# Sign masks of four instead of three units in seven on ScalarE, in the counting stage of a four-layer graph network

**Trace summary.** The page is one execution under the profiler, slowest core; times in us unless marked ns, Lnnn a source line. Parts: engine busy times, 40 slices in busy tenths (PEclk is TensorE's granted clock), DMA queues, the critical chain, the costliest instruction groups (busy, mean ns, idle before and its releaser), DMA issues.

```text
span 14210.1 us, 349666 instructions
## 1 busy us (share of the span) xinstructions
PE 10696.0 (75%) x110544; PEld 9484.2 (67%) x110545; DVE 8449.5 (59%) x17797; ACT 5033.3 (35%) x16099; POOL 8334.9 (59%) x7913
## 2 busy tenths in 40 slices
PE   5277767799899986998576777866777777777775
PEld 5255555677777766887455555655777777777775
DVE  9777777899999998999211111023444444444443
ACT  0155555688888876998000000001101110111111
POOL 0144444567677675888655553005777777777774
PEclk8699999999999998999899999985555555555555
DMA  9711111244444441111999999972222222222225
GB/s 361 106 34 34 34 34 34 77 153 156 148 158 153 155 146 45 33 32 38 336 388 374 386 387 379 405 284 77 76 76 76 75 76 76 76 75 76 76 76 52
DMA packets 2067669, 2073.05 MB, mean 146 GB/s; under 512 B 1358023, under 2 KB 1599305, under 8 KB 2057164
## 3 DMA queue, kind: packets, MB, share of 16 engines
q1 hardware_dynamic: 1494492, 759.83, 19.7%
q10 hardware_dynamic: 359536, 973.13, 17.8%
q0 software_dynamic: 212992, 332.69, 8.9%
HBM read 1453.81 MB, written 610.89 MB: 145 GB/s over the span
## 4 chain that ended last, share of the span: by engine, by line
PE 23%; DMA 22%; DVE 17%; issue 14%; POOL 13%; DVEq 5%; SPq 5%; ACT 1%; ACTq 1%; POOLq 0%
DMA area<-countfile 16%; POOL area L909 13%; PE bank L1039 5%; PE bank L1023 3%; DVE area L1955 3%; DVEq L1681 3%; PE bank L1041 3%; PE bank L1175 2%; DMA area<-fileA 2%; DVE area L1688 2%; PE bank L1120 2%; DMA area<-table,area 2%; PE bank L1077 2%; PE bank L1158 2%; SPq L608 2%
## 5 line engine op out<-in xcount | busy, mean ns | idle before, releaser
L790 POOL DMA_INDIRECT fileA<-area,posS x3328 | 4354.6, 1308 | 1274.6 <-issue 928.0
L909 POOL DMA_INDIRECT area<-table,area x3328 | 3364.9, 1011 | 1974.1 <-DMA area<-fileA 1009.5
L1120 PE MATMUL bank<-area 128*128 128x128 f16 x28812 | 1968.7, 220 | 776.9 <-DMA area<-countfile 684.3
L1120 PEld LDWEIGHTS bank<-area 128*128 128x128 f16 x28812 | 1623.7, 98 | 1121.9 <-DMA area<-countfile 1053.7
L1175 PE MATMUL bank<-area 128*128 x6656 | 1526.2, 424 | 1094.3 <-DVE area L2112 1093.0
L1175 PEld LDWEIGHTS bank<-area 128*128 128x128 f32 x6656 | 1450.1, 330 | 1158.9 <-issue 1158.9
L1039 PE MATMUL bank<-area 128*128 128x261 f16 x9604 | 1931.6, 279 | 19.6 <-DVE area L1764 10.3
L1329 ACT COPY area<-bank 128x512 f32<-128x512 f32 x832 | 447.1, 589 | 4005.8 <-PE bank L1165 4005.8
L1041 PE MATMUL bank<-area 128*128 128x131 f16 x9604 | 1791.3, 223 | 0.0
L784 POOL COPY posS<-area 128x8 int32 x416 | 188.5, 453 | 2509.2 <-DMA area<-fileB 2508.9
L2101 DVE TENSOR_TENSOR area<-area 128x512 f32<-128x512 f32 x416 | 292.8, 704 | 2106.9 <-DMA area<-table,area 2106.9
(11 more groups left out here) (289 smaller groups left out, 19086.2 us busy)
## 6 DMA issues: line engine op xcount, KB each, us to landing
area<-countfile ACTq DMA_DIRECT2D x2058, 448.0 KB
countfile<-area SPq DMA_DIRECT2D x686, 448.0 KB
fileA<-area SPq DMA_DIRECT2D x64, 1742.0 KB, 40.9
area<-fileA SPq DMA_DIRECT2D x416, 268.0 KB
area<-in_edge_attr SPq DMA_DIRECT2D x1664, 64.0 KB
fileA<-area,posS POOLq DMA_INDIRECT x3328
area<-table,area POOLq DMA_INDIRECT x3328
recB<-fileB SPq DMA_DIRECT2D x1664, 7.0 KB
```

The lines of the kernel that those rows point to most:

```text
L790: pool.indirect_dma_start(fileA, bass.IndirectOffsetOnAxis(ap=posS[:, r, t:t + 1], axis=0), rowA[:, r, t, :], None).then_inc(s_scA[r], 16)
L909: pool.indirect_dma_start(gat[:, q, t, :], None, table[LAST], bass.IndirectOffsetOnAxis(ap=rec[:, q, t, A_IDX:A_IDX + 1].bitcast(I32), axi ...
L1120: mm = nc.tensor.matmul(bank[2 * par + h][:, 0:XW], cring[:, k % RINGC, j, h * P:h * P + P], X2[p % 2][:, a, :, :].rearrange("p k f -> p ( ...
```

**Starting point.**

- time, median of 3 runs: 14278.38 us (14267.38 to 14279.55)
- time of the profiled execution: 14211.62 us
- its span: 14210.1 us
- busy PE, DVE, ACT, POOL, of the span: 75%, 59%, 35%, 59%
- first and last mask on ScalarE (L1251): 2742.5 us, 5301.6 us
- masks on ScalarE: 1050

**Reference program.**

```python
h = jnp.maximum(_layernorm(x, axis=-1), 0.0)
s_i = h @ w_i
s_j = h @ w_j
e = jax.nn.leaky_relu(s_i[dst] + s_j[src], 0.01)      # with self loops appended
e_exp = jnp.exp(e - e_max[dst])
alpha = e_exp / segment_sum(e_exp, dst)[dst]
out = relu(segment_sum(alpha[:, None] * h[src], dst))
x = x + out
```

**Modification.** ScalarE makes the masks of units 0, 2, 4 and 6 of each chunk instead of 1, 3 and 5. The lines that read `BY_ACT` stay as they are: ScalarE issues one more instruction per chunk, and VectorE's compare-and-multiply becomes a minimum in four units of seven instead of three.

```diff
     UNIT = 2.0 ** 13
     STEEP = 2.0 ** 66
-    BY_ACT = (1, 3, 5)
+    BY_ACT = (0, 2, 4, 6)
     KB = NBLK + 1
```

**Estimate beforehand.** VectorE (6.75 us) and ScalarE (6.80 us) level bound the build's chunk; with 0.28 us on top, 7.08 us, 0.28 us less over 343 chunks: 96 us, less a fifth about 75 us, so 14,203 us, range 14,155 to 14,285 us.

**Effect.** New time over old: 1.0034, so close to no change.

The kernel with the change takes 14325.92 us (median, 14312.84 to 14334.44), the one before 14278.88 us in the same runs: 1.0034 times as long, 95% interval 1.0023 to 1.0045. The change makes it slower by about 47 us. The profiled execution has a span of 14315.4 us. By the first and the last count copy of ScalarE the build takes 2602.9 us (2767.1 to 5370.0 us) instead of 2560.4 us (2741.9 to 5302.3 us): 42.5 us of the loss lie in it. The spans of the two profiled executions differ by more, 105 us; the other 63 us lie ahead of the build and behind it.

The account below looks back on a forecast made before the run.

Parts of the forecast that it names:

- VectorE set the pace: In the build, VectorE busy 96% is the pacing engine; cheaper instructions take 0.33 us per chunk off it, to 6.75 us.
- the floor of a chunk: In an average build chunk of 7.36 us, ScalarE rises to about 6.80 us, level with VectorE; no chunk goes below that.
- today's 0.28 us of overhead: Part of an average chunk outside the busiest engine's work, kept on top of 6.80 us, giving 7.08 us.
- the closing of a strip would give the gain: Saving must come from chunks where VectorE closes a strip and ScalarE waits; in ordinary chunks the gain is doubtful.
- The slower case: ScalarE wins nothing back at closings; ordinary chunks go from 6.59 to about 6.8 us, kernel about 14,340 us; slower: chance 0.12.

**Why the change made the kernel slower where a gain was forecast.**

In this part a unit is one table of edge counts: TensorE counts it into one of two PSUM banks, ScalarE copies it out (in masked units it first makes the mask), VectorE compares and multiplies or, with a mask, takes the minimum. Seven units are a chunk, 14 chunks a strip; VectorE closes a strip in chunk 0 of the next. An ordinary chunk is one away from the passage between strips and from chunks 5 and 6, where ScalarE waits for the DMA queue that stores the counts.

**The main cause.** In the ordinary chunk ScalarE's fourth mask takes back all that VectorE saves, and VectorE is no longer behind the other engines, so that their waits, which used to run in part while VectorE still had work, are paid in full. With VectorE's cheaper instructions alone (ScalarE still making three masks) the kernel was 84 us faster than before, 14189.2 against 14272.7 us; with ScalarE's four masks alone (VectorE issuing the old instructions) it was 80 us slower, 14353.2 us; both together are 47 us slower, 14325.9 against 14278.9 us. The halves do not add up: beside the cheaper instructions the fourth mask costs 131 us (the 84 and the 47), not 80, since it lengthens the ordinary chunk from about 6.3 to 6.61 us there, and from 6.59 only to 6.67 us beside the old instructions.

**Right: VectorE set the pace, and its saving was real.** The prediction took 0.33 us per chunk off VectorE. An ordinary chunk took 6.59 us, VectorE's work without a gap; with VectorE's cheaper instructions alone it took 6.27 to 6.37 us. TensorE is the next bound there, at 0.90 to 0.91 us per unit.

**Wrong: the floor of a chunk was worked out from busy shares.** The prediction added 0.72 us of mask to ScalarE's busy 6.08 us, got a floor of 6.80 us beside VectorE's 6.75 us, put today's 0.28 us of overhead on top of it, and so came to 0.28 us gained in each of 343 chunks. This is the step that failed. 7.36 us was an average over ordinary chunks of 6.59 us and over the passages between strips, and an ordinary chunk had no 0.28 us to keep: it could gain only what the handoff of the count tables from TensorE to ScalarE allows. They pass through two banks (that these are the reason is read from the code, no run gave them more). A plain unit next to a masked one lets ScalarE keep TensorE's pace, 1.79 to 1.82 us for the two; a second mask right behind the first takes 1.20 us for one unit, and TensorE waits. Units 0, 2, 4, 6 have one such pair, unit 6 and the next chunk's unit 0. The ordinary chunk came to 6.61 us: the pace went over from VectorE to ScalarE and TensorE, and nothing was gained. Four masks at units 1, 3, 4, 5, with two such pairs and the same work, gave 6.89 us and a kernel 76 us slower than before; three at 0, 3, 6, with one pair, gave 6.67 us and a kernel 50 us slower than three at 1, 3, 5. Without the row sums, which make ScalarE's copies shorter, four masks gave 6.42 us.

**Wrong: the closing of a strip would give the gain.** The prediction put the saving where VectorE closes a strip and ScalarE waits. That stretch went from 15.57 to 15.62 us. VectorE's cheaper instructions alone brought 0.72 us there, ScalarE's four masks alone cost 0.71 us: units 0 and 6, at which VectorE waits for ScalarE around the closing, now had a mask in front of the count copy. With three masks at 0, 3, 6 it was 0.35 us longer than before, with four at 1, 3, 4, 5 it was 0.14 us shorter.

**Where the 47 us come from: the lost lead.** As long as VectorE was the slowest, ScalarE and TensorE ran ahead of it, and part of their waits passed while VectorE still had units to work off. The waits in the build before, 2800 to 5250 us (in total, times, longest; L1253 is ScalarE's count copy, L1251 its mask, L1764 VectorE's minimum, L1767 its compare-and-multiply, L1023 TensorE's counting):

```profile
DVE area L1767 <- ACT area L1253: 69.7, 57, 2.0
...
ACT area L1253 <- DMA countfile<-area: 30.6, 31, 2.2
PE bank L1023 <- issue: 24.9, 10, 2.7
...
PE bank L1023 <- ACT area L1253: 8.0, 14, 1.2
...
DVE area L1764 <- ACT area L1253: 1.3, 3, 0.6
```

and after:

```profile
DVE area L1764 <- ACT area L1253: 179.7, 292, 2.9
...
PE bank L1023 <- issue: 30.9, 10, 3.2
PE bank L1023 <- ACT area L1253: 30.0, 32, 2.7
ACT area L1251 <- DMA countfile<-area: 21.8, 20, 2.6
```

ScalarE waits no longer for the count store than before, 21.8 against 30.6 us, and TensorE stalls on issue about as long. But VectorE now waits for ScalarE 179.7 us instead of 71.0. About 52 us of that are 205 waits of some 0.25 us, which the ordinary chunk leaves it now that its own work is shorter; the other 87 waits make 128 us. One wait of 0.69 us for the count store in the kernel before, ScalarE's row and then VectorE's rows at that time:

```profile
4132.59 0.60 ACT L1253 ACTIVATE area<-bank 128x512 f16<-128x512 f32 x1 [0.69 <-DMA countfile<-area]
```

```profile
4132.43 0.42 DVE L1764 TENSOR_TENSOR area<-area 128x512 f16<-128x512 bf16 x1
4132.76 1.41 DVE L1767 SCALAR_TENSOR_TENSOR area<-area,nsj 128x512 f16<-128x512 f32 x2
4134.09 1.09 DVE L1746 TENSOR_TENSOR area<-area,lo_b 128x1792 bf16<-128x1792 bf16 x1
```

and one of the same length after the change:

```profile
4918.65 0.72 ACT L1251 ACTIVATE area<-area,cntf 128x512 bf16<-128x512 f32 x1 [0.69 <-DMA countfile<-area]
```

```profile
4918.60 0.41 DVE L1764 TENSOR_TENSOR area<-area 128x512 f16<-128x512 bf16 x1
4920.07 0.43 DVE L1764 TENSOR_TENSOR area<-area 128x512 f16<-128x512 bf16 x1 [1.05 <-ACT area L1253]
```

Before, VectorE still had units to work off and did not stop; after, it stood for 1.05 us. So it goes with all of them: of the 31 waits before, 14 reached VectorE, which stood 9.5 us behind them; of the 20 after, all did, and it stood 28.9 us. The lead is lost wherever VectorE is no longer the slowest, and not through the fourth mask only: chunks 5 and 6 together took 0.53 us more than two ordinary ones before, 1.36 us after the change, about 1.6 us with VectorE's cheaper instructions alone and about 1.4 us with ScalarE's four masks alone.

Of the 1.82 us that a strip grew, 0.87 lie in chunks 5 and 6, where ScalarE waits for the count store. With the loads that block that queue moved to a later chunk, four masks came within 19 us of three (14279.2 and 14260.4 us). By the times that is 28 of the 47 us, with some 15 us of uncertainty on either distance. By the timelines it is less: the builds then differ by 26.6 us instead of 42.5 us, and chunks 5 and 6 by 0.39 us per strip instead of 0.87, about 12 us over the strips. So these waits are shown to be a part of the loss, between a quarter and somewhat over half of it.

Another 0.65 us per strip lie at the beginning of a strip. They fall on every second one, where the loop over pairs of strips begins anew: from the fifth strip on, the chunk there took 7.8 to 8.9 us before and 8.9 to 10.1 us after, against 6.6 and 6.5 us in the strips between. TensorE's waits named "issue" in the fences above, up to 2.7 and 3.2 us long, are of this kind. The Trainium skill, in "Runtime: NRT & Kernel Launch", section "Instruction fetch mechanics", says that a taken branch whose target lies outside the fetched pages holds the engine until the target page has come; the trace agrees as far as the place and the name of the wait go. No run here shows the fetch itself or took the loop away, so that this part of the loss is the same lost lead is read from the trace and not shown by an experiment.

**The slower case.** The prediction named 14,340 us for it, by ordinary chunks of about 6.8 us because ScalarE would win nothing in the closing. The time came within 14 us of that and the closing indeed gave nothing, but the ordinary chunk was 6.61 us, 0.02 us longer than before; the loss came mostly from the waits at the strip's beginning and in chunks 5 and 6. So the nearness of the number is luck.

**What to carry to other kernels.**

In this kernel the engine that was 96% busy was also a buffer: as long as it was the slowest, the others ran ahead of it and most of what ScalarE waited for the count store cost it nothing (VectorE stood for 9.5 us behind 30.6 us); with two engines levelled by moving work, those waits were paid in full. So before work is moved, look beside the busy shares at one ordinary period in the timeline, and ask unit by unit whether the taker can keep the pace through the buffers that lie between. Changing one engine's instructions at a time, with the other's left as they were, gives the price of either half.

**What was not expected of the hardware.**

Leaving the row sums out of ScalarE's copies hardly mattered with three masks, though the trace books an accumulator read of 195 ns for each of the 2450 copies: the build went from 2560.4 to 2556.9 us. Copies back to back came 0.48 us apart instead of 0.57, but a masked and a plain unit still took 1.81 us together, TensorE's pace. With four masks the same omission took 49 us off the build, from 2602.9 to 2553.6 us: there ScalarE's copy lay on the path.
